# Feed-forward: x transposed by SyncE's DMA queue in place of TensorE, and the sums of squares made by VectorE in place of GpSimd

## The edit

Each normalized tile of the next group is now split before it is transposed: ScalarE casts `g_xn` to fp16 into `xh[:, 0]`, VectorE subtracts it from `g_xn` into `xh[:, 1]`, both in a ring of two slots. SyncE transposes either piece, 128x512 fp16, from SBUF into `g_xts` with `dma_start_transpose`, in one queue with the stores of the group before. TensorE's transposes of groups 1 to 7 are gone, and its first `up` of a group waits for the eight DMA transposes. A slot of `xh` is written again when both its transposes are done. The running sum of squares moves from GpSimd to VectorE (`add_square`); GpSimd keeps the bias additions and the two powers. Group 0 is transposed as before. `colsum` and `pick` now lie in the space of `t1`.

```diff
             g_xts = (g_xt, sb(ffn, "g_xt_odd", [P, 2, DB, GT * P], f16))
+            xh = sb(ffn, "xh", [P, 2, 2, D], f16)
             sq = sb(ffn, "sq", [P, 4, GT * P])
             s12 = sb(ffn, "s12", [P, 2, GT * P])
             gw = sb(ffn, "gw", [P, 2, HB, GT * P], f16)
-            colsum = sb(ffn, "colsum", [6, D])
-            pick = sb(ffn, "pick", [6, 2, P])
...
+            colsum = t1[0:6, 0, :]
+            pick = t1[0:6, 1, 0:2 * P].rearrange("p (a n) -> p a n", a=2)
...
                 @block.sync
                 def _(sp):
-                    with sp.Fori(0, NG - 1) as g:
+                    def turn(g, tt):
+                        n = GT * (g - 1) + tt + 1
+                        if tt == 0 and g > 1:
+                            sp.wait_ge(z_prod, HB * (g - 1))
+                        sp.wait_ge(xh_ready, n)
+                        sp.dma_start_transpose(g_xts[g % 2][:, 0, :, tt * P:(tt + 1) * P], xh[:, 0, tt % 2, :]).then_inc(x_turned[tt % 2], 16)
+                        sp.wait_ge(xl_ready, n)
+                        sp.dma_start_transpose(g_xts[g % 2][:, 1, :, tt * P:(tt + 1) * P], xh[:, 1, tt % 2, :]).then_inc(x_turned[tt % 2], 16)
+
+                    def store(g, tt):
+                        sp.wait_ge(ob_ready, GT * g + tt + 1)
+                        sp.dma_start(out_v[:, 2 * g + tt // 2:2 * g + tt // 2 + 1, tt % 2, :],
+                                     ob[:, tt % 2:tt % 2 + 1, :]).then_inc(stored[tt % 2], 16)
+
+                    for g in range(NG):
                         for tt in range(GT):
-                            sp.wait_ge(ob_ready, GT * g + tt + 1)
-                            sp.dma_start(out_v[:, ds(2 * g + tt // 2, 1), tt % 2, :],
-                                         ob[:, tt % 2:tt % 2 + 1, :]).then_inc(stored[tt % 2], 16)
+                            if g:
+                                store(g - 1, tt)
+                            if g + 1 < NG:
+                                turn(g + 1, tt)
...
                         for h in range(HB):
-                            if h:
-                                pool.wait_ge(sq_done, HB * g + h + 1)
-                            if h == 1:
-                                g_.tensor_tensor(s12[:, 1], sq[:, 0], sq[:, 1], ALU.add).then_inc(s2_done, 2)
-                            elif h:
-                                pool.wait_ge(s2_done, HB * g + h)
-                                g_.tensor_tensor(s12[:, 1], s12[:, 1], sq[:, h % 4], ALU.add).then_inc(s2_done, 1)
...
-                    def transpose_x(g, tt, first):
-                        pe.wait_ge(g_xn_ready, GT * g + tt + 1)
-                        if tt == 0 and first:
-                            pe.wait_ge(c_done, 1)
-                        if tt == 1 and not first:
-                            pe.wait_ge(sums_out, g - 1)
-                        if tt >= 2:
-                            pe.wait_ge(g_xt_ready, GT * g + tt - 1)
-                        for k in range(DB):
-                            last = nc.tensor.transpose(XT_BANKS[tt][:, k * P:(k + 1) * P], g_xn[:, tt, k * P:(k + 1) * P], ident[:])
-                        last.then_inc(g_xt_prod, 1)
...
-                    def token_sums(g, final):
+                    def token_sums(g, first):
                         pe.wait_ge(s1_done, HB * g + HB)
                         pe.wait_ge(s2_done, HB * g + HB)
-                        if final:
+                        if first:
+                            pe.wait_ge(c_done, 1)
+                        else:
                             pe.wait_ge(sums_out, g)
-                        else:
-                            pe.wait_ge(g_xt_ready, GT * g + 2 * GT)
...
+                    def group(g, par, first=False):
+                        if first:
+                            pe.wait_ge(g_xt_ready, GT)
+                        else:
+                            pe.wait_ge(x_turned[0], 16 * GT * g)
+                            pe.wait_ge(x_turned[1], 16 * GT * g)
...
-                            if not final and n in (3, 5, 7, 9):
-                                transpose_x(g + 1, (n - 3) // 2, first)
                             if n == 12:
-                                token_sums(g, final)
+                                token_sums(g, first)
...
-                    def x_high(g, par, tt):
-                        act.wait_ge(g_xt_prod, GT * g + tt + 1)
-                        a_.copy(g_xts[par][:, 0, :, tt * P:(tt + 1) * P],
-                                XT_BANKS[tt][:, :].rearrange("p (k n) -> p k n", k=DB)).then_inc(g_xt_hi, 1)
+                    def x_high(g, tt, first):
+                        act.wait_ge(g_xn_ready, GT * g + tt + 1)
+                        if not (first and tt < 2):
+                            act.wait_ge(x_turned[tt % 2], 16 * GT * (g - 1) + 32 * (tt // 2))
+                        a_.copy(xh[:, 0, tt % 2, :], g_xn[:, tt, :]).then_inc(xh_ready, 1)
...
-                    def x_low(g, par, tt):
-                        dve.wait_ge(g_xt_hi, GT * g + tt + 1)
-                        v.tensor_tensor(g_xts[par][:, 1, :, tt * P:(tt + 1) * P],
-                                        XT_BANKS[tt][:, :].rearrange("p (k n) -> p k n", k=DB),
-                                        g_xts[par][:, 0, :, tt * P:(tt + 1) * P], ALU.subtract).then_inc(g_xt_ready, 1)
+                    def x_low(g, tt):
+                        dve.wait_ge(xh_ready, GT * (g - 1) + tt + 1)
+                        v.tensor_tensor(xh[:, 1, tt % 2, :], g_xn[:, tt, :], xh[:, 0, tt % 2, :], ALU.subtract).then_inc(xl_ready, 1)
...
+                    def add_square(g, h):
+                        dve.wait_ge(sq_done, HB * g + h + 1)
+                        if h == 1:
+                            v.tensor_tensor(s12[:, 1], sq[:, 0], sq[:, 1], ALU.add).then_inc(s2_done, 2)
+                        elif h:
+                            dve.wait_ge(s2_done, HB * g + h)
+                            v.tensor_tensor(s12[:, 1], s12[:, 1], sq[:, h % 4], ALU.add).then_inc(s2_done, 1)
...
                             if h == DQ - 1:
-                                for k in range(DQ):
+                                for k in range(1, DQ):
+                                    add_square(g, k)
                                     add_sum(g, k)
                             elif h >= DQ:
                                 add_sum(g, h)
+                                add_square(g, h)
...
-                                x_low(g + 1, 1 - par, (h - 9) // 2)
+                                x_low(g + 1, (h - 9) // 2)
                                 if norm_ahead:
+                                    dve.wait_ge(xl_ready, GT * g + (h - 9) // 2 + 1)
                                     scale_group(g + 2, ((h - 9) // 2,))
```

More of the change, by code:

```diff
@@ L992, in build @@
             SB = bank(ffn, "SB")
-            XT_BANKS = (XB, SB, XB, SB)
             (picked, c6, c6_out, cwb, c_done,
              z_prod, gelu_done, sq_done, s1_done, s2_done, gw_hi, gw_ready, r_prod, st_prod, sseq, ge_ready, grs_ready,
-             r_read, fin, ob_ready, sums_out, x_biased) = (sem("f_" + n) for n in (
+             r_read, fin, ob_ready, sums_out, x_biased, xh_ready, xl_ready) = (sem("f_" + n) for n in (
                 "pick_made", "column_sums", "column_sums_out", "column_sums_bcast", "consts_done",
@@ L1000, in build @@
                 "sq_done", "s1_done", "s2_done", "gw_hi", "gw_ready", "r_product", "stats_product", "stats_seq", "ge_ready",
-                "grs_ready", "r_read", "final_seq", "ob_ready", "sums_out", "x_biased"))
+                "grs_ready", "r_read", "final_seq", "ob_ready", "sums_out", "x_biased", "x_hi", "x_lo"))
+            x_turned = [sem("f_x_turned0"), sem("f_x_turned1")]
             stored = [sem("f_stored0"), sem("f_stored1")]
@@ L1028, in _ @@
                     g_ = nc.gpsimd
-                    g_.memset(pick[:], 1.0).then_inc(picked, 1)
+                    g_.memset(pick, 1.0).then_inc(picked, 1)
                     pool.wait_ge(picked, 1)
@@ L1129, in spread_sums @@
                         pe.wait_ge(picked, 2)
[L1130 to L1134, removed]
+                        mm(SB[:, :], pick[:, 0, :], colsum, start=True, stop=True)
+                        mm(XB[:, :], pick[:, 1, :], colsum, start=True, stop=True).then_inc(cwb, 1)
+                    def group(g, par, first=False):
[4 more added lines that the diff above has]
+                            pe.wait_ge(x_turned[1], 16 * GT * g)
                         for h in range(LEAD):
@@ L1145, in group @@
                                 spread_sums()
-                            if not final and n in (3, 5, 7, 9):
-                                transpose_x(g + 1, (n - 3) // 2, first)
                             if n == 12:
-                                token_sums(g, final)
+                                token_sums(g, first)
                     group(0, 0, first=True)
```

(7 more changed lines are left out.)

## What the kernel has to compute

```python
def _absmean_core(W):
    gamma = jnp.mean(jnp.abs(W)) + EPS
    Ws = W / gamma
    return jnp.sign(Ws) * jnp.minimum(jnp.round(jnp.abs(Ws)), 1.0), gamma
...
def _L0_ffn_ref(x, W_fc, ln_w, ln_b, W_proj):
    h = jnp.einsum('btd,hd->bth', x, absmean(W_fc))
    h = jax.nn.gelu(h, approximate=False)
    h = layernorm(h, ln_w, ln_b)
    return jnp.einsum('bth,dh->btd', h, absmean(W_proj))
x = x + jnp.tanh(g_xattn[0]) * _L0_xattn_ref(_layernorm(x, axis=-1), ctx_1024, w_q, w_k, w_v, w_o)
x = x + jnp.tanh(g_ffn[0]) * _L0_ffn_ref(_layernorm(x, axis=-1), W_fc, ln_w, ln_b, W_proj)
```

## The kernel as it stood

| | before |
|---|---|
| Median of three runs | 856.61 us (856.27 to 858.28) |
| Profiled execution, its own time | 857.52 us |
| Its span in the trace | 855.6 us |
| TensorE matmuls busy | 825.1 us, 96% |
| VectorE busy | 723.3 us, 85% |
| ScalarE busy | 413.0 us, 48% |
| GpSimd busy | 406.4 us, 48% |
| Mean granted TensorE clock | 0.992 |
| Chain that ended last, TensorE's share | 54% |

### Profiler output for the unedited kernel

One profiled execution on the slowest core, in us unless ns is written; L12 is line 12 of the kernel. 1 busy time (PEld: TensorE's weight loads), 2 busy tenths in 40 slices (PEclk: granted clock), 3 DMA queues, 4 the chain that ended last, 5 costly groups with the idle time before them and its releaser, 6 DMA issues.

```text
span 855.6 us, 15781 instructions
## 1 busy us (share of the span) xinstructions
PE 825.1 (96%) x5872; PEld 503.8 (59%) x5872; DVE 723.3 (85%) x1058; ACT 413.0 (48%) x675; POOL 406.4 (48%) x304
## 2 busy tenths in 40 slices
PE   5889999999999999989999999999999999999997
PEld 4577777777777788744454454544544544545443
DVE  7799899999999989868959959869689599597696
ACT  2366554444333334445536545365275365453651
POOL 2320007988888800013726636437247266363372
PEclk9899999999999999999999999999999999999999
DMA  8056440111111000000000000000000000000001
GB/s 286 1 198 227 170 169 26 50 51 51 53 50 53 12 0 1 2 1 1 1 0 13 38 1 13 38 0 25 25 0 37 12 12 37 0 12 37 1 25 74
DMA packets 16545, 38.53 MB, mean 45 GB/s; under 512 B 1664, under 2 KB 2176, under 8 KB 16512
## 3 DMA queue, kind: packets, MB, share of 16 engines
q1 hardware_dynamic: 16512, 38.09, 12.4%
HBM read 29.69 MB, written 8.39 MB: 45 GB/s over the span
## 4 chain that ended last, share of the span: by engine, by line
PE 54%; issue 1%; DVE 0%; ACT 0%; POOL 0%; POOLq 0%; ACTq 0%
PE Z L1090 26%; PE R L1101 25%; PE SB L1115 1%; PE SB L1082 1%; PE XB L1082 1%; PE XB L1123 0%; DVE t L1228 0%; POOL s L1056 0%; POOLq L1011 0%; PE SB L1130 0%; DVE t L1252 0%; PE XB L1131 0%; ACT gw L1174 0%; ACT gf L1168 0%; ACTq L1011 0%
## 5 line engine op out<-in xcount | busy, mean ns | idle before, releaser
L1101 PE MATMUL R<-wt,gw 128*128 128x512 f16 x1024 | 236.7, 379 | 0.0
L1056 POOL TENSOR_TENSOR s<-s,sq 128x512 f32<-128x512 f32 x112 | 161.0, 1437 | 128.2 <-ACT sq L1179 128.1
L1168 ACT ACTIVATE gf<-Z 128x512 f32<-128x512 f32 x128 | 75.6, 591 | 213.8 <-PE Z L1090 213.8
L1101 PEld LDWEIGHTS R<-wt,gw 128*128 128x128 f16 x1024 | 100.2, 98 | 113.2 <-issue 0.8
L1205 DVE SCALAR_TENSOR_TENSOR gw<-gf,wsc,gw 128x512 f16<-128x512 f32 x128 | 124.1, 969 | 46.6 <-ACT gw L1174 46.5
L1213 DVE TENSOR_TENSOR s<-s,gf 128x512 f32<-128x512 f32 x112 | 144.9, 1294 | 0.6
L1090 PE MATMUL Z<-g_xt,wt 128*128 128x512 f16 x512 | 117.9, 379 | 1.1 <-PEq L562 1.1
L1090 PE MATMUL Z<-g_xt_odd,wt 128*128 128x512 f16 x512 | 117.7, 379 | 0.0
L1174 ACT ACTIVATE gw<-gf,wsc 128x512 f16<-128x512 f32 x128 | 92.4, 722 | 4.4
L681 PE MATMUL psum<-wo,ot 128*128 128x512 f16 x384 | 88.2, 379 | 6.6 <-DVE ot L852 6.6
L196 PE MATMUL psum<-xt,wq 128*128 128x256 f16 x768 | 91.4, 273 | 0.7 <-DVE pr L952 0.7
(11 more groups left out here) (149 smaller groups left out, 1121.9 us busy)
## 6 DMA issues: line engine op xcount, KB each, us to landing
xs<-x SPq DMA_DIRECT2D x16, 512.0 KB, 5.6
wt<-w_ffn SPq DMA_DIRECT2D x8, 1024.0 KB, 5.4
wc<-w_ffn SPq DMA_DIRECT2D x16, 512.0 KB, 3.2
out<-ob SPq DMA_DIRECT2D x28, 256.0 KB, 2.0
wt<-wk_t SPq DMA_DIRECT2D x1, 1024.0 KB, 6.3
wt<-wq_t SPq DMA_DIRECT2D x1, 1024.0 KB, 8.5
wt<-wv_t SPq DMA_DIRECT2D x1, 1024.0 KB, 11.5
wt<-wo_t SPq DMA_DIRECT2D x1, 1024.0 KB, 13.3
```

Of the source, the lines that this page charges most:

```text
L1056: g_.tensor_tensor(s12[:, 1], s12[:, 1], sq[:, h % 4], ALU.add).then_inc(s2_done, 1)
L1101: last = mm(R[tt][:, :], gw[:, a, h, tt * P:(tt + 1) * P], wpr[:, h, :], start=(h == 0 and a == 0), stop=(h == HB - 1 and a == 1))
L1168: a_.activation(gf[:, h % GR], Z[h % NZ][:, :], ACT.Gelu, scale=1.0 / X_SCALE).then_inc(gelu_done, 1)
```

## Timing with the edit

The edit saved 1.5% of the run time.

| | before | after |
|---|---|---|
| Median | 856.50 us (856.27 to 858.28, 4 runs) | 843.42 us (843.12 to 844.90, 4 runs) |
| Ratio | | 0.9846, 95% interval 0.9829 to 0.9864 |
| Span of the profiled run | 855.6 us | 843.2 us |
| First feed-forward product starts at | 376.9 us | 377.1 us |
| From there to the end of the span | 478.7 us | 466.1 us |

The change is faster by 1.5%. The start of the feed-forward part moves between 374.8 and 377.1 us from one profiled run to the next, also where nothing ahead of it differs. The stretch from there to the end is therefore the cleaner number for two traces; it became 12.6 us shorter.

What follows compares the result with a forecast made beforehand. TensorE's gapless stream was taken to set the feed-forward time, with VectorE staying below a group's length. Taking 28 transpose sets of 0.44 us, 12.3 us, off about 857 us gave 845 us as likeliest, 80% range 842 to 878 us.

Steps and rivals of the forecast that it cites:

- the sum of 12.3 us: TensorE's feed-forward stream: 28 sets of transposes, four per group for seven groups, leave it at 0.44 us each.
- a cost that VectorE would just bear: VectorE per group: 15 new additions of squares cost about 9 to 10 us.
- the new additions and the relief about cancel: VectorE per group: 15 additions cost 9 to 10 us; running sums, weighting and the rest regain about as much.
- VectorE stays below a group's length: VectorE in the feed-forward part: expected to stay below a group's length of about 57 us.
- a little behind TensorE while the biases run: VectorE during GpSimd's four bias additions per group: perhaps slightly behind TensorE, with no size given.
- 2 to 3.5 us each: DMA transposes of 128 KB pieces, two per tile: estimated from a 256 KB store landing in 2.0 us.
- about 8 us from the last low piece to the next group: Group end: low piece ready about 608.9, next group at 617.4, leaving about 8 us for the last two DMA transposes.
- strongest case against itself: Slow DMA transposes: four pairs need 36 us, have 29; TensorE waits 7 us in seven groups, 893 us; slower by >0.3%: 0.28.
- the price per wait: TensorE before each of seven groups, if DMA transposes are slow: 7 us of waiting each, 49 us in all.

## Review

### Why the prediction was right

**The main cause.** In the feed-forward part TensorE's stream had no gap, and 28 sets of four transposes left it. One set held the stream for 0.44 us, together 12.3 us. The kernel became 13.1 us faster (856.5 to 843.4), and the feed-forward part 12.6 us shorter in the traces; the runs of one kernel lie 1.8 to 2.0 us apart. With the same transposes put back into TensorE's stream and their results thrown away, all else as changed, the kernel took 856.4 us. So the sum of 12.3 us was right and its cause is shown.

**What the prediction left out: the gain needs both halves.** It treated the move of the running sum of squares to VectorE as a cost that VectorE would just bear. The two halves alone give nothing: the squares on VectorE alone took 856.5 us, the DMA transposes alone 858.3 us. Only together they take 843.4 us. With the DMA transposes and the squares still on GpSimd, TensorE waited for the low piece that VectorE makes, twice in each of five groups and once in each of two others, 12.2 us booked in front of its matmuls, and the feed-forward part was 14.2 us longer than in the changed kernel. With 14 of GpSimd's 15 additions per group cut to 8 columns and left in their places, which leaves most of the sum of squares out, the same kernel took 844.1 us. So that loss needs GpSimd's time on its additions beside VectorE's.

**How VectorE fared.** The prediction said that the new additions and the relief about cancel, and that VectorE stays below a group's length. That held: VectorE was busy 700.3 us against 723.3 us, since its running sums fell from 1.29 to 0.74 us each, and per group it is now busy 47 of 57 us. A VectorE addition took 0.68 us with GpSimd quiet and 1.75 us beside a GpSimd addition. The Trainium skill, page "SBUF — State Buffer", section "Who interferes with whom", says that a VectorE instruction with two SBUF inputs contends with a GpSimd instruction that reads SBUF, and that one with at most one SBUF input, outside the 2-port modes, does not. The traces agree: the split of x took 0.67 to 0.68 us all 28 times while one of its inputs was in PSUM, also beside a GpSimd addition (at 608.25 us, with one running from 607.04 to 609.45), and up to 1.75 us once both were in SBUF.

But the sum over a group was the wrong test for a deadline inside it. With the DMA transposes alone VectorE was busy 731.1 us, 85% of the span, the same share as before, and still set the time. What counts is when the low pieces of blocks 11 and 15 are done: the 9th step of the second product on TensorE needs the first, the 13th the second. In the traced group, before the change, block 11 was 1.5 us early and block 15 1.05 us; with the DMA transposes alone they were 1.5 and 1.0 us late; in the changed kernel block 15 is the closest, 0.55 us early. The prediction's "a little behind TensorE while the biases run" pointed to the right place and gave it no price. That the changed kernel meets both deadlines was not worked out, and that part came right by luck.

**The DMA transposes.** The estimate was 2 to 3.5 us each, with about 8 us from the last low piece to the next group. Measured: 2.5 us from issue to landing for 128 KB in the median, 4.0 us at most; 7.4 us from the last low piece to the next group, of which 4.8 us are left after the last landing. With every high piece transposed twice in a row, which holds a tile back by 2.7 us, the kernel took 843.5 us, the same. The Trainium skill, page "Advanced Engine Details and Errata", section "X-Bar Transpose (TRN2)", says that such transposes are as fast as ordinary DMAs. The trace bears it out in part. A transpose landed 2.5 us after its issue and a plain store of twice the bytes after 2.1 us; its issue held SyncE's queue for 1.19 to 1.22 us, the store's for 0.33 us.

**The other side.** The prediction's strongest case against itself was slow DMA transposes: 9 us per tile, 7 us of waiting in each of seven groups, 893 us (857 - 12 + 49 is 894; 893 comes from the unrounded terms). The transposes were not slow. With both pieces transposed twice a tile took 8.2 us of the queue and the kernel took 896.5 us (two runs). So the danger was real, and the price per wait was set too low: on top of the 5.4 us of waiting per group, TensorE began again at a granted clock near 0.50, and its first products took 14.7 us more over the kernel, 2.1 us per group.

### What to carry to other kernels

When work leaves the stream that sets the time, ask what the shortened stream will wait for next. Read the margin at each deadline inside the period (here 1.5 and 1.05 us at two blocks), and not only the busy share of the other engines, and look at how many of their instructions run slow beside GpSimd. A change that gives nothing alone can be what makes another one pay, so undo the parts one at a time before either is called useless.

### What the runs showed of the hardware

- Moving 120 additions from GpSimd to VectorE made VectorE's busy time fall by 23 us, because other VectorE instructions no longer ran at 1.75 us in place of 0.68 us. The two engines together were busy 197 us less (406.4 + 723.3 against 232.6 + 700.3).
- A DMA transpose of 128x512 fp16 from SBUF to SBUF held SyncE's queue for 1.2 us, while a store of 256 KB, twice the bytes, held it for 0.33 us. In the changed kernel TensorE's step stayed at 1.73 us per set of eight matmuls while they ran.
- An idle time of 5.9 us on TensorE was followed by a granted clock of 0.50 at 641 to 644 us, and by 1.00 from 648 us on. Behind waits of 1.4 and 0.9 us in the kernel with the DMA transposes alone it stood at 1.00 (598 to 606 us and 609.3 to 611 us).
